# Part of the drives of a selective scan made by ScalarE and TensorE, and more read-outs on GpSimd

### What does this kernel compute?

```python
def step(h, inp):
    dt_t, B_t, C_t, x_t = inp
    dA = jnp.exp(dt_t[:, :, None] * A)
    h = dA * h + (dt_t * x_t)[:, :, None] * B_t[:, None, :]
    y = jnp.einsum('bds,bs->bd', h, C_t)
    return (h, y)
_, ys = lax.scan(step, h0, (dt.transpose(1, 0, 2), Bs.transpose(1, 0, 2), Cs.transpose(1, 0, 2), xc.transpose(1, 0, 2)))
y = ys.transpose(1, 0, 2) + xc * D_param
```

### What was edited?

In each chunk the drives of states 6, 9, 12 and 15 are no longer made by GpSimd. TensorE turns DTX once per chunk to rows of tokens (eight 128x128 transposes, copied out by ScalarE); ScalarE multiplies each of the eight blocks by its tokens' column of B; TensorE turns the eight scaled blocks back, into the PSUM buffer in which that state's decay lay before, and the decay of that state goes to SBUF instead. The column of B comes from one more turn of the rows of B and C per image. GpSimd reads out states in the numbers 5, 6, 7 and 7 of the four chunks in place of 4 each. The load of the next tokens and the residual adds on GpSimd are moved some states later. The kernel is renumbered to match: waits and slots count only the drives that GpSimd makes.

```diff
@@ -23,7 +23,10 @@
 NS = 16
 TAPS = 4
 NI = NC * NS
-POOL_READS = (2, 6, 10, 14)
+POOL_READS = ((2, 8, 10, 12, 14), (2, 6, 8, 10, 12, 14), (2, 4, 6, 8, 10, 12, 14), (2, 4, 6, 8, 10, 12, 14))
+TURNED_DRIVES = (6, 9, 12, 15)
+
+SCALED_AT = {6: ((4, 4), (5, 4)), 9: ((6, 2), (7, 3), (8, 3)), 12: ((9, 2), (10, 3), (11, 3)), 15: ((12, 2), (13, 3), (14, 3))}
 B_SLOTS = 4
 STATE_SLOTS = 3
 NB = L // P
@@ -56,7 +59,27 @@
 
 
 def on_pool(i):
-    return i % NS in POOL_READS
+    return i % NS in POOL_READS[i // NS]
+
+
+def is_turned(i):
+    return i % NS in TURNED_DRIVES
+
+
+def turned_drives(i):
+    return sum(is_turned(j) for j in range(i))
+
+
+def pool_drives(i):
+    return i - turned_drives(i)
+
+
+def pool_driven(d):
+    return [j for j in range(NI) if not is_turned(j)][d]
+
+
+def rows_in_slot(k):
+    return sum(q % 2 == k for q in range(pool_reads(NI)))
 
 
 def pool_reads(i):
@@ -226,10 +250,16 @@
         STATE = (H[:, 0, :], H[:, 1, :], STD)
 
         def c_rep(q):
-            return T[:, q, :] if q < 2 else X1_XT[:, q % 2 * L:(q % 2 + 1) * L]
+            return T[:, q % 2, :] if q < len(POOL_READS[0]) else X1_XT[:, q % 2 * L:(q % 2 + 1) * L]
 
         def log_tile(c):
             return SZ[:, c, :] if c < 2 else X.rearrange("p n c -> p (n c)")[:, (c - 2) * L:(c - 1) * L]
+
+        def scaled_tile(c):
+            return (XC[:, 1, :] if c else log_tile(2)).rearrange("p (n d) -> p n d", n=NB)
+
+        DECAY_SB = XC[:, 0, :]
+        B_TOK = FB[:, 0:NB * NC * len(TURNED_DRIVES)].rearrange("p (n c k) -> p n c k", n=NB, c=NC)
 
         def square_tile(c):
             return H[:, c % 2, :]
@@ -362,6 +396,7 @@
                     load_next(1)
                 if i == X_AT:
                     sp.wait_ge(dt_done, NC)
+                    sp.wait_ge(turned_ready, len(TURNED_DRIVES))
                     load_x(0)
             with sp.Fori(1, B) as b:
                 store_bc(b)
@@ -625,6 +668,7 @@
                 dt_linear(b, 2)
                 dt_linear(b, 3)
                 bc_linear(b)
+                bc_turn(b)
                 z_pair(b, 0)
                 z_pair(b, 1)
                 pe.wait_ge(fold_dve, FOLD_DVE)
@@ -684,9 +730,29 @@
                         return
                     if last_on_dve(i - 1) >= 0:
                         pe.wait_ge(dve_read, b * dve_reads(NI) + dve_reads(i))
+                    if s == TOK_AT + 1:
+                        pe.wait_ge(tok_copied, b * (NC + 1) + (c + 2))
                     for h in range(NH):
                         m = mm(psum[:, 4 + h, :], sel[:, s, :], BCS[:, c, h * HL:(h + 1) * HL], True, True)
                     m.then_inc(crep_ready, 1)
+
+                def dtx_turn(c):
+
+                    i = c * NS + TOK_AT
+                    assert on_pool(i) and not on_pool(i + 1)
+                    pe.wait_ge(dtx_done, b * NC + c + 1)
+                    pe.wait_ge(dve_read, b * dve_reads(NI) + dve_reads(i))
+                    for n in range(NB):
+                        m = turn(psum[:, 4 + n // 4, (n % 4) * P:(n % 4 + 1) * P], DTX[:, c, n * P:(n + 1) * P])
+                    m.then_inc(tok_turned, 1)
+
+                def turned_drive(i):
+                    c, k = i // NS, i % 2
+                    pe.wait_ge(h_ready, b * NI + (i - 1))
+                    pe.wait_ge(scaled, b * turned_drives(NI) + turned_drives(i) + 1)
+                    for n in range(NB):
+                        m = turn(psum[:, 2 * k + n // 4, (n % 4) * P:(n % 4 + 1) * P], scaled_tile(c)[:, n, :])
+                    m.then_inc(turned_ready, 1)
 
                 def direct(c):
                     if c:
@@ -931,6 +1007,8 @@
                 for c in range(2, NC):
                     exp_of(b, c)
                     logs_of(b, c)
+                    if c == 2:
+                        bc_tokens(b)
                 silu_z(b, 0)
                 silu_z(b, 1)
 
@@ -982,6 +1060,8 @@
                         logs_of(b, c)
                 tm_copy(p, 0)
                 token_rsqrt(p)
+                if go_on:
+                    bc_tokens(b)
                 tm_copy(p, 1)
                 if not go_on:
                     last_norm(p, range(NB))
@@ -999,10 +1079,36 @@
                         act.wait_ge(h_ready, b * NI + (i - 1))
                     if c and s == 3:
                         act.wait_ge(ym_done, b * NC + c)
-                    nc.scalar.activation(decays[i % 2], DT[:, c, :], ACT.Exp, scale=a_neg[:, s:s + 1]).then_inc(da_ready, 1)
+                    nc.scalar.activation(DECAY_SB if is_turned(i) else decays[i % 2], DT[:, c, :], ACT.Exp, scale=a_neg[:, s:s + 1]).then_inc(da_ready, 1)
+
+                def dtx_tokens(c):
+                    act.wait_ge(tok_turned, b * (NC + 1) + (c + 2))
+                    nc.scalar.activation(DTX_TOK.rearrange("p n d -> p (n d)"),
+                                         psum[:, 4:6, :].rearrange("p h n -> p (h n)"), ACT.Copy).then_inc(tok_copied, 1)
+
+                def scale_blocks(i):
+                    c, s = i // NS, i % NS
+                    for k, at in enumerate(TURNED_DRIVES):
+                        done = 0
+                        for after_state, n_blocks in SCALED_AT[at]:
+                            if after_state == s:
+                                if done == 0:
+                                    act.wait_ge(turned_ready, b * turned_drives(NI) + (c * len(TURNED_DRIVES) + k))
+                                for n in range(done, done + n_blocks):
+                                    m = nc.scalar.activation(scaled_tile(c)[:, n, :], DTX_TOK[:, n, :], ACT.Copy,
+                                                             scale=B_TOK[:, n, c, k:k + 1])
+                                if done + n_blocks == NB:
+                                    m.then_inc(scaled, 1)
+                            done += n_blocks
 
                 for i in range(NI):
                     decay(i)
+                    if i % NS == TOK_AT + 2:
+                        dtx_tokens(i // NS)
+                        if i // NS == 0:
+                            act.wait_ge(dt_done, b * NC + 3)
+                        act.wait_ge(tok_copied, b * (NC + 1) + (i // NS + 2))
+                    scale_blocks(i)
                     if i == 1 and after:
                         silu_z(b, 0)
                         silu_z(b, 1)
@@ -1081,18 +1187,21 @@
                     pool.wait_ge(fb_done, b)
 
                 def drive(i):
-                    c, k = i // NS, i % B_SLOTS
+                    if is_turned(i):
+                        return
+                    c, d = i // NS, pool_drives(i)
+                    k = d % B_SLOTS
                     if i % NS == 0:
                         pool.wait_ge(dtx_done, b * NC + c + 1)
-                    if i >= STATE_SLOTS:
-                        pool.wait_ge(h_ready, b * NI + (i - STATE_SLOTS + 1))
-                    pool.wait_ge(b_loaded[k], b * (NI // B_SLOTS * 16) + (i // B_SLOTS + 1) * 16)
-                    nc.gpsimd.tensor_tensor(DRIVE[i % STATE_SLOTS], B_REP[k], DTX[:, c, :], ALU.mult).then_inc(drive_ready, 1)
+                    if d >= len(DRIVE):
+                        pool.wait_ge(h_ready, b * NI + (pool_driven(d - len(DRIVE)) + 1))
+                    pool.wait_ge(b_loaded[k], b * (pool_drives(NI) // B_SLOTS * 16) + (d // B_SLOTS + 1) * 16)
+                    nc.gpsimd.tensor_tensor(DRIVE[d % len(DRIVE)], B_REP[k], DTX[:, c, :], ALU.mult).then_inc(drive_ready, 1)
 
                 def read_out(i):
                     pool.wait_ge(h_ready, b * NI + (i + 1))
                     q = pool_reads(i)
-                    pool.wait_ge(c_loaded_rows[q % 2], b * (pool_reads(NI) // 2 * 16) + (q // 2 + 1) * 16)
+                    pool.wait_ge(c_loaded_rows[q % 2], b * (rows_in_slot(q % 2) * 16) + (q // 2 + 1) * 16)
                     if i >= 2:
                         pool.wait_ge(ysum_done, b * NI + (i - 1))
                     nc.gpsimd.tensor_tensor(HC[:, i % 2, :], c_rep(q), STATE[i % STATE_SLOTS], ALU.mult).then_inc(pool_read, 1)
@@ -1101,7 +1210,7 @@
                     drive(i)
                     if i == STATE_SLOTS - 1:
                         steps_of_dt(b, 2)
-                    if i == 8:
+                    if i == TURNED_DRIVES[1]:
                         steps_of_dt(b, 3)
                     if i == FIRST_AT + 2 * NB + NB // 2 + 1:
                         first_shift(b + 1)
@@ -1397,9 +1506,13 @@
                         else:
                             dve.wait_ge(dve_read, b * dve_reads(NI) + dve_reads(j + 1))
                     dve.wait_ge(da_ready, b * NI + (i + 1))
-                    dve.wait_ge(drive_ready, b * NI + (i + 1))
-                    v.tensor_tensor_scan(STATE[i % STATE_SLOTS], decays[i % 2], DRIVE[i % STATE_SLOTS], 0.0, ALU.mult,
-                                         ALU.add).then_inc(h_ready, 1)
+                    if is_turned(i):
```

(41 more changed lines are left out.)

### What did one profiled run look like?

How to read it: one execution, slowest core, us unless ns; L and a number is a source line. 1 busy time by engine, 2 the same in 40 slices (tenths; PEclk the granted TensorE clock), 3 DMA queues, 4 the chain that set the end, 5 groups by cost and what they waited for, 6 DMA issues and landing times. The chain is left out here.

```text
span 1916.9 us, 20726 instructions
## 1 busy us (share of the span) xinstructions
PE 1523.3 (79%) x5841; PEld 932.5 (49%) x5842; DVE 1258.3 (66%) x1415; ACT 772.8 (40%) x1218; POOL 1144.1 (60%) x602
## 2 busy tenths in 40 slices
PE   5567778957777877777896777767289999999997
PEld 2222225612223542222453222245178888888897
DVE  3589997589998678999848999963822222222222
ACT  7735435744443764543385344332022212222122
POOL 0799880479896068989217999800055455555543
PEclk9799999979999989999998999988589999999999
DMA  3365540146563036565004755481012222222222
GB/s 99 133 238 196 197 176 1 60 177 254 178 217 101 1 131 233 193 204 200 26 12 150 285 195 200 143 350 55 15 39 39 33 39 38 33 38 38 35 32 28
DMA packets 80689, 230.64 MB, mean 120 GB/s; under 512 B 12845, under 2 KB 31606, under 8 KB 77271
## 3 DMA queue, kind: packets, MB, share of 16 engines
q1 hardware_dynamic: 64694, 210.93, 31.1%
q0 software_dynamic: 15904, 18.66, 6.1%
HBM read 208.15 MB, written 19.82 MB: 119 GB/s over the span
## 5 line engine op out<-in xcount | busy, mean ns | idle before, releaser
L408 PE MATMUL psum<-HC_sb,ident_sb 128*128 128x512 f32 x1024 | 502.3, 616 | 98.7 <-DVE HC_sb L1411 50.2
L1002 ACT ACTIVATE psum<-experts_sb 128x1024 f32<-128x1024 f32 x256 | 285.2, 1117 | 492.4 <-DVE experts_sb L1401 363.5
L408 PE MATMUL psum<-experts_sb 64*128 64x512 f32 (+5 forms) x962 | 308.1, 551 | 180.1 <-DVE HC_sb L1411 100.2
L1401 DVE TENSOR_TENSOR_SCAN experts_sb<-psum,DBX_sb 128x1024 f32<-128x1024 f32 x172 | 389.8, 2278 | 36.9 <-POOL DBX_sb L1090 26.7
L408 PEld LDWEIGHTS psum<-HC_sb,ident_sb 128*128 128x128 f32 x1024 | 190.7, 194 | 323.6 <-issue 134.3
L408 PEld LDWEIGHTS psum<-experts_sb 64*128 64x128 f32 (+5 forms) x962 | 97.1, 153 | 418.6 <-DVE HC_sb L1411 191.3
L1817 ACT ACTIVATE hgt_sb<-psum_moe,b_sb 128x256 f32<-128x256 f32 (+1 forms) x312 | 116.2, 455 | 380.2 <-PE psum_moe L1724 380.2
L1969 DVE TENSOR_TENSOR YS_sb<-psum_moe,b_sb 128x256 f32<-128x256 f32 x71 | 30.2, 425 | 354.4 <-PE psum_moe L1724 354.4
L1724 PE MATMUL psum_moe<-XGT_sb,w1s_sb 128*128 128x256 f32 (+1 forms) x1248 | 254.7, 363 | 0.0
L1701 POOL DMA_INDIRECT out<-YS_sb,scat_sb x71 | 130.8, 1842 | 204.5 <-DVE YS_sb L1973 189.3
L1724 PE MATMUL psum_moe<-experts_sb,hgt_sb 128*128 x1136 | 251.7, 379 | 0.7 <-DVE YS_sb L1969 0.7
(11 more groups left out here) (287 smaller groups left out, 1642.8 us busy)
## 6 DMA issues: line engine op xcount, KB each, us to landing
DA_sb<-bc_rows SPq DMA_DIRECT2D x128, 512.0 KB, 4.0
experts_sb<-bc_rows SPq DMA_DIRECT2D x64, 512.0 KB, 4.3
SQ_sb<-bc_rows SPq DMA_DIRECT2D x64, 512.0 KB, 5.1
X_XT_sb<-bc_rows SPq DMA_DIRECT2D x56, 512.0 KB, 5.5
experts_sb<-w1T SPq DMA_DIRECT2D x8, 1024.0 KB, 18.6
experts_sb<-w2T SPq DMA_DIRECT2D x8, 1024.0 KB, 20.6
X_sb<-x_tok SPq DMA_DIRECT2D x5, 1024.0 KB, 7.2
T_sb<-bc_rows SPq DMA_DIRECT2D x8, 512.0 KB, 6.3
```

Of the source, the lines that this page charges most:

```text
L408: return nc.tensor.matmul(o, lhsT, rhs, start=start, stop=stop, **k)
L1002: nc.scalar.activation(decays[i % 2], DT[:, c, :], ACT.Exp, scale=a_neg[:, s:s + 1]).then_inc(da_ready, 1)
L1401: v.tensor_tensor_scan(STATE[i % STATE_SLOTS], decays[i % 2], DRIVE[i % STATE_SLOTS], 0.0, ALU.mult, ALU.add).then_inc(h_ready, 1)
```

### What were the times without the change?

| | before |
|---|---|
| profiled execution, us | 1918.7 |
| its span, us | 1916.9 |
| busy: TensorE, VectorE, ScalarE, GpSimd, us | 1523.3, 1258.3, 772.8, 1144.1 |
| granted TensorE clock, mean | 0.946 |
| busy in 750 to 850 us: TensorE, VectorE, ScalarE, GpSimd | 75.1, 95.4, 45.3, 90.9 |
| busy in 1300 to 1917 us (experts): the same | 552.5, 185.5, 129.0, 274.0 |
| one scan (L1401), read-out (L1411), decay (L1002), ns | 2278, 1201, 1117 |
| one drive (L1090), read-out on GpSimd (L1098), ns | 2352, 2349 |

### What was expected?

The prediction took VectorE's scans and read-outs in the four scan phases, one per image, to bound the kernel. Its terms, 40 + 8 - 4, gave 44 us saved, so 1875 us, range 1855 to 1897.

### Did it help?

Change in run time: -0.4%.

The kernel after takes 1913.2 us (median of eight runs, 1907.35 to 1917.85), the kernel before 1919.6 us beside it: ratio 0.996, 95% interval 0.9945 to 0.9975. It is faster, but by some 7 us, 0.4%, and not by the 44 us that were forecast. The profiled execution took 1908.5 us with a span of 1906.3 us, at a granted TensorE clock of 0.945.

The account below looks back on a forecast made before the run.

Parts of the forecast that it names:

- Nine read-outs per phase leave VectorE, 1.12 us each, 40 us: Scan phases: moving nine read-outs to GpSimd takes 10.1 us per phase, 40 us in all, off the path setting the end.
- So its waits should not grow, and I count 2 us less of them per phase: Scan phases: GpSimd has 16.4 us less work per phase, so VectorE waits 8 us less for it in all.
- TensorE and ScalarE have room for what is added, at a charge of 4 us in all: Scan phases: added transposes and scaled blocks fit; 1 us charged per phase, tight where the next image's first norm runs.
- The way to a slower kernel: ScalarE, some 33 states per phase: 0.59 us blocks run 0.7 us too long per state; about 1970 us, slower 0.06.
- The sum: Whole kernel: 40 us of read-outs plus 8 us of waits less 4 us charged, 44 us saved.

### Why the prediction missed

The main cause of the outcome: the change kept SyncE's loads in the order of the states. In this order the rows of B, which GpSimd needs for its drives, stood behind loads and a store whose waits had become long, so GpSimd, though it had less to do, got its rows late. VectorE's waits for GpSimd's drives in the scan phases rose from 29.6 to 50.1 us and took back 20.5 of the 40 us that the change freed. Shown by the kernel with nothing but the order of the loads changed, the row of B for state i+3 ahead of the row of C for state i and of the store of the previous image's tokens: 1871.8 us, 41 us less than the changed kernel (2.3% by the ratios), with those waits at 13.6 us.

- **Nine read-outs per phase leave VectorE, 1.12 us each, 40 us.** Right, and near in size: with the loads in time, giving these read-outs back to VectorE cost 35 us, after 4 us that it waited less for drives.
- **"So its waits should not grow, and I count 2 us less of them per phase."** This, VectorE's waits for GpSimd, is the step that failed. It went by GpSimd's total, 16 drives fewer against nine read-outs more, and 16.4 us less per phase was true: GpSimd's busy time fell from 1144 to 1080 us. But when a drive can start is set by its row of B as well. In the phase of image 3 SyncE stood 107 us at rows of C, waiting for GpSimd's read-outs (before, most of its waits were for drives, 134 us), and 22.3 us at a store of tokens (15.1 before). In the four phases GpSimd's drives started 60 us, added up, after the instruction ahead and the scan that frees their buffer had ended, held by their row alone; before the change it was 9 us, and under 1 us with the loads in the new order. In place of 8 us less, VectorE waited 20.5 us more for drives.
- **What part each of SyncE's waits had.** With three loads put ahead of the store alone, the kernel took 1896.5 us; with the rows of B three states ahead of the rows of C from state 12 of each image on, 1884.5 us. Beside the 1913.2 us of the changed kernel the two parts, by their ratios 0.8% and 1.5%, make up the 2.3% of the whole order.
- **TensorE and ScalarE have room for what is added, at a charge of 4 us in all.** Right for the new drives: the scans that take turned drives waited 0.0 us in the whole kernel. The charge was too small: with two thirds of ScalarE's scaled blocks left out the kernel took 1905.6 us, 7.6 us less. Part of it can be the store, which waits for ScalarE's norm of the last tokens: in image 3 it then went out 23.2 us after the phase began, and in the changed kernel 28.2 us. A scaled block took 0.39 us (0.4 was estimated), and in a row they follow each other faster: the 128 of a phase took 41.7 us, where 51 were counted. The Trainium skill, "ScalarE: Activation LUTs", Rules for kernel authors, budgets about 0.3 us per activation and 0.83 ns per element, an estimate of 0.41 us for 128 elements; the trace's 0.39 us for one is near it, its 0.33 us of busy time per block is less.
- **The way to a slower kernel: a block costs 0.59 us, and ScalarE falls behind.** It did not come, as a block cost 0.39 us. ScalarE does not set the pace either: with 21 of 32 blocks left out VectorE still waited 48.1 us for drives, in place of 50.1.
- **The sum.** 40 us off and 20.5 us of new waits for drives leave 19.5 us. Ordinary scans waited 3.2 us for ScalarE's decays, which they did not before, and read-outs 2.2 us more for TensorE (19.9 us against 17.7), which leaves 14. The profiles show the four phases 12.3 us shorter and the stretches outside them 1.7 us longer, together the 10.6 us by which the two profiled spans differ; the other 2 us inside the phases were not followed. The medians of eight runs differ by 6.4 us.

That a waiting load holds those behind it is what the trace shows: in image 3 a row of C was issued 0.17 us after the read-out it waited for, the row of B 0.59 us behind it, though its slot had been free for 11 us, and the drive that needs it started 4.9 us after that. The Trainium skill, "Perfetto Trace Analysis", DMA Instruction — HWDGE (DVE, Sync), draws the wait for semaphores as a step of the sequencer, ahead of the making of descriptors; the trace agrees, as the row of B went out only those 0.59 us behind the waiting load.

### What carries over to other kernels?

When work moves between engines, list for each instruction that is left what it waits for, its loads included, and read the waits of the queue that issues them: an engine with less to do can still be late. Where a load that waits for a consumer stands ahead of a load that only needs a free slot, put the second first; here three states of lead were worth 41 us with no instruction added or taken away. Look first whether such a load is what comes late: in the kernel before, where drives were held by their row for only 9 us, the same order was worth 0.5%. The Trainium skill, "DMA: Bandwidth & Descriptors", Rules for kernel authors, says to "Issue the DMA early, do compute, wait on its semaphore late"; the runs here agree, with these 41 us, and show that early means early in the issuing queue, not only that the buffer is free.

### What did the runs show of the hardware that was not expected?

The store of one image's tokens, 22.3 us of waiting on SyncE, cost VectorE two waits of 2.4 and 2.6 us, which ended 11 and 17 us after the store went out, when the drives that GpSimd had made ahead were used up. ScalarE's 128-element blocks come out at 0.33 us each in a busy row, under the 0.39 us that a single one takes in the records, so the durations of neighbours overlap. A scan of 128x1024 elements that takes its drive from PSUM and its decay from SBUF costs the same as the other way round: 2271 against 2281 ns.
